# Pair 0's ScalarE and VectorE order, conv2 by halves, and the last output block in two parts

**Profiler page.** One profiled execution on the slowest core, in us unless ns is written; L12 is line 12 of the kernel. 1 busy time (PEld: TensorE's weight loads), 2 busy tenths in 40 slices (PEclk: granted clock), 3 DMA queues, 4 the chain that ended last, 5 costly groups with the idle time before them and its releaser, 6 DMA issues.

```text
span 2021.6 us, 24266 instructions
## 1 busy us (share of the span) xinstructions
PE 2010.1 (99%) x8842; PEld 1658.3 (82%) x8842; DVE 1501.6 (74%) x2124; ACT 1211.3 (60%) x1737; POOL 2.2 (0%) x11
## 2 busy tenths in 40 slices
PE   9999999999999999999999999999999999999999
PEld 6788888888888888888888888888888888888887
DVE  6977686686876867868668678686686876866864
ACT  5755655656556565566566555565656556565554
POOL 0000000000000000000000000000000000000000
PEclk9999999999999999999999999999999999999999
DMA  9876969869599797997999998988969779697685
GB/s 209 98 129 77 117 91 114 120 73 142 74 104 126 68 131 90 98 139 56 124 97 101 131 76 107 101 109 108 103 93 99 133 84 113 90 121 111 78 63 84
DMA packets 1069576, 211.39 MB, mean 105 GB/s; under 512 B 1065360, under 2 KB 1069456, under 8 KB 1069456
## 3 DMA queue, kind: packets, MB, share of 16 engines
q1 hardware_dynamic: 1069312, 209.78, 91.4%
q10 hardware_dynamic: 144, 0.05, 0.0%
HBM read 107.00 MB, written 102.76 MB: 104 GB/s over the span
## 4 chain that ended last, share of the span: by engine, by line
PE 95%; DVE 2%; SPq 1%; ACT 1%; DMA 0%; issue 0%; DVEq 0%; ACTq 0%
PE o_ps L330 17%; PE o_ps L332 17%; PE o_ps L331 17%; PE w_ps L313 8%; PE w_ps L315 8%; PE w_ps L314 8%; PE z_ps L313 6%; PE z_ps L315 6%; PE z_ps L314 6%; DVE yd L706 1%; SPq L229 0%; SPq L240 0%; DVE q_lo L646 0%; DVE yd L673 0%; DMA w_raw<-w_dram 0%
## 5 line engine op out<-in xcount | busy, mean ns | idle before, releaser
L706 DVE SCALAR_TENSOR_TENSOR yd<-yd,params 128x448 f32<-128x448 f32 (+2 forms) x1176 | 645.3, 615 | 0.0
L330 PE MATMUL o_ps<-q_hi,w_hi 128*128 128x512 f32 x1568 | 610.2, 389 | 0.6 <-DVE q_lo L712 0.5
L332 PE MATMUL o_ps<-q_hi,w_lo 128*128 128x512 f32 x1568 | 610.0, 389 | 0.0
L331 PE MATMUL o_ps<-q_lo,w_hi 128*128 128x512 f32 x1568 | 610.0, 389 | 0.0
L646 DVE TENSOR_TENSOR q_lo<-yd,q_hi 128x1024 fp32r<-128x1024 f32 x192 | 232.8, 1224 | 319.5 <-ACT q_hi L414 319.5
L500 ACT ACTIVATE xs<-o_ps 128x512 f32<-128x512 f32 x392 | 230.0, 587 | 228.6 <-PE o_ps L332 228.1
L414 ACT ACTIVATE q_hi<-yd 128x1024 fp32r<-128x1024 f32 x192 | 200.0, 1053 | 261.4 <-DVE yd L673 179.8
L330 PEld LDWEIGHTS o_ps<-q_hi,w_hi 128*128 128x128 f32 x1568 | 294.3, 188 | 62.5 <-DVE q_lo L712 0.9
L332 PEld LDWEIGHTS o_ps<-q_hi,w_lo 128*128 128x128 f32 x1568 | 294.3, 188 | 61.1
L331 PEld LDWEIGHTS o_ps<-q_lo,w_hi 128*128 128x128 f32 x1568 | 294.3, 188 | 61.0
L313 PE MATMUL w_ps<-q_hi,wc_hi 128*128 128x512 f32 x768 | 299.2, 390 | 4.0 <-DVE q_lo L646 4.0
(11 more groups left out here) (46 smaller groups left out, 1320.6 us busy)
## 6 DMA issues: line engine op xcount, KB each, us to landing
xs<-x_dram SPq DMA_DIRECT2D x272, 256.0 KB, 5.2
out_dram<-xs SPq DMA_DIRECT2D x272, 256.0 KB, 6.4
xs<-x_dram SPq DMA_DIRECT2D x16, 240.0 KB, 4.1
out_dram<-xs SPq DMA_DIRECT2D x16, 240.0 KB, 6.1
xs<-x_dram SPq DMA_DIRECT2D x16, 224.0 KB, 4.0
out_dram<-xs SPq DMA_DIRECT2D x16, 224.0 KB, 8.1
xs<-x_dram SPq DMA_DIRECT2D x16, 208.0 KB, 4.1
out_dram<-xs SPq DMA_DIRECT2D x16, 208.0 KB, 6.1
```

Source lines behind the costliest of these rows:

```text
L330: nc.tensor.matmul(o, hi, q_hi[:, n % 2, j, :], start=False, stop=False, skip_group_check=True)
L331: nc.tensor.matmul(o, hi, q_lo[:, n % 2, j, :], start=False, stop=False, skip_group_check=True)
L332: last = nc.tensor.matmul(o, lo, q_hi[:, n % 2, j, :], start=False, stop=(j == MB - 1), skip_group_check=True)
L706: nc.vector.scalar_tensor_tensor(d, yd[:, Y_OF[q], c, of], taps[:, m, tap:tap + 1], d, ALU.mult, ALU.add).then_inc(sides_done[q], 1)
```

**Timings so far.**

| what | value |
|---|---|
| time, median of 3 (range) | 2023.47 us (2023.25 to 2023.57) |
| profiled execution: its own time, its span | 2023.35 us, 2021.6 us |
| TensorE matmuls (PE): busy | 2010.1 us, 99% |
| VectorE (DVE), ScalarE (ACT): busy | 1501.6 us (74%), 1211.3 us (60%) |
| chain of work that ended last | PE 95%, DVE 2%, SPq 1%, ACT 1% |
| one matmul of 512 columns | lasts 0.39 us, the next starts 0.23 us after it |
| granted clock of TensorE | 1.00 in every stretch of the first 200 us |

**Reference program.**

```python
y = jnp.einsum('nchw,oc->nohw', x, w1[:, :, 0, 0]) + b1[None, :, None, None]
z = y.reshape(B, T, IC, H, W).transpose(0, 3, 4, 2, 1).reshape(B * H * W, IC, T, 1)
out = _dwconv_t(z, wb1, bb1) + _dwconv_t(z, wb2, bb2) + _dwconv_t(z, wb3, bb3) + _dwconv_t(z, wb4, bb4)
out = out.reshape(B, H, W, IC, T).transpose(0, 4, 3, 1, 2).reshape(BT, IC, H, W)
out = jnp.einsum('nihw,oi->nohw', out, w2[:, :, 0, 0]) + b2[None, :, None, None]
return x + out
```

**Change tried.** In pair 0, y21 goes to the buffer D12 and y22 to Y_B, so y22 no longer waits for the D11 taps; these taps move behind S1_T1's split, the last two into pair 1. ScalarE's order in pair 0 is changed. conv2 of units 1 and 47 now goes over blocks 0 to 3 with the first half of d, then with the second, then blocks 4 to 7, as unit 0's did already. The last output block of the last unit is computed, read and stored in two halves of 256 columns. The core of the diff:

```diff
+        last_ps = o_ps[OB - 1], o_ps[0]
...
-        Y_OF = {D11: Y_A, D21: Y_B, D22: Y_A, D12: Y_C}
+        def y_of(p, q):
+            if p == 0:
+                return {D11: Y_A, D21: D12, D22: Y_B, D12: Y_C}[q]
+            return {D11: Y_A, D21: Y_B, D22: Y_A, D12: Y_C}[q]
...
...
# SyncE, last unit
+            for k in range(KB - 1):
+                store_block(u, k)
+            (clip, s, n, of), = pieces(u)
+            for h in range(2):
+                sp.wait_ge(last_read, h + 1)
+                t = slice(h * T // 2, (h + 1) * T // 2)
+                sp.dma_start(out_v[clip, :, t, KB - 1, s:s + n],
+                             xs[:, u % RING, KB - 1, t, of:of + n]).then_inc(last_stored, 16)
...
# TensorE
+            def conv2_by_halves(u):
+                conv2(u, 0, OB, 0, MH)
+                conv2(u, 0, OB, MH, MB)
+                conv2(u, OB, KB)
+            def last_block():
+                u, k = UNITS - 1, KB - 1
+                n = operand_of_d(u)
+                for h in range(2):
+                    pe.wait_ge(*((o_seeded, KB * u + k + 1), (last_seeded, 1))[h])
+                    cols = slice(h * COLS // 2, (h + 1) * COLS // 2)
+                    o = last_ps[h][:, cols]
+                    for j in range(MB):
+                        hi, lo = w2_hi[:, j, k, :], w2_lo[:, j, k, :]
+                        qh, ql = q_hi[:, n % 2, j, cols], q_lo[:, n % 2, j, cols]
+                        nc.tensor.matmul(o, hi, qh, start=False, stop=False, skip_group_check=True)
+                        nc.tensor.matmul(o, hi, ql, start=False, stop=False, skip_group_check=True)
+                        last = nc.tensor.matmul(o, lo, qh, start=False, stop=(j == MB - 1), skip_group_check=True)
+                    last.then_inc(last_done, 1)
...
-                    conv2(a(p - 1))
+                    if p == 1:
+                        conv2_by_halves(a(p - 1))
+                    else:
+                        conv2(a(p - 1))
...
-            conv2(a(PAIRS - 1))
-            conv2(b(PAIRS - 1))
+            conv2_by_halves(a(PAIRS - 1))
+            conv2(b(PAIRS - 1), 0, KB - 1)
+            last_block()
...
# ScalarE: begin_y11 of pair 1 waits for D11's taps instead of D22's; begin_y22
-                act.wait_ge(sides_done[D11], SIDES * turn(D11, p + 1))
-                begin(Y_A, c, w_ps, MH, y22_begun)
+                if p == 0:
+                    act.wait_ge(sides_done[D21], SIDES)
+                else:
+                    act.wait_ge(sides_done[D11], SIDES * turn(D11, p + 1))
+                begin(y_of(p, D22), c, w_ps, MH, y22_begun)
...
-            split_w2(0)
             for c in range(MH):
                 first_y_of(1, c)
             for c in range(MH):
                 act.wait_ge(first_y, MH + c + 1)
-                center(D21, c)
-                split_x(operand_of(0, A12_B21), a(0), 1, c)
+                center(-1, D21, c)
+            split_x(operand_of(0, A12_B21), a(0), 1, 0)
+            split_x(operand_of(0, A12_B21), a(0), 1, 1)
+            split_w2(0)
+            split_d(0, 0)
+            split_d(0, 1)
+            seed(0, 0)
+            seed(0, 1)
             split_w2(1)
-            for k in range(OB):
-                seed(0, k)
+            seed(0, 2)
+            seed(0, 3)
...
                 take_out(ua, 5)
-                if p == 0:
-                    split_sum(S4_B22, S4, 4)
-                take_out(ua, 6)
# pair 0 only
+                    split_t(p, S2_T2, 0)
+                    split_t(p, S2_T2, 1)
+                    take_out(ua, 6)
+                    take_out(ua, 7)
+                    split_sum(S4_B22, S4, 4)
                     split_t(p, A22_T4, 0)
                     split_t(p, A22_T4, 1)
                 begin_y22(p, 0)
...
+            x_last = x_of(UNITS - 1, KB - 1, KB)[:, 0, :]
+            for k in range(KB - 1):
                 take_out(b(PAIRS - 1), k)
+                if k == OB:
+                    act.wait_ge(o_read, KB * (UNITS - 1) + k + 1)
+                    nc.scalar.activation(last_ps[1][:, COLS // 2:COLS], x_last[:, COLS // 2:COLS], ACT.Identity,
+                                         bias=b2_t[:, KB - 1:KB]).then_inc(last_seeded, 1)
+            for h in range(2):
+                act.wait_ge(last_done, h + 1)
+                cols = slice(h * COLS // 2, (h + 1) * COLS // 2)
+                nc.scalar.activation(x_last[:, cols], last_ps[h][:, cols], ACT.Copy).then_inc(last_read, 1)
...
# VectorE
             side(-1, D11, 5)
+            side(-1, D21, 0)
+            split_x(0, A12_B21, 0)
+            split_x(0, A12_B21, 1)
             split_w2(0)
-            split_x(0, A12_B21, 0)
-            side(-1, D21, 0)
-            split_x(0, A12_B21, 1)
-            side(-1, D21, 1)
             split_d(0, 0)
             split_d(0, 1)
+            side(-1, D21, 1)
...
+                if p == 1:
+                    side(p - 1, D11, 4)
+                    side(p - 1, D11, 5)
+                    split_d(ua, 0)
+                    split_d(ua, 1)
+                    side(p - 1, D21, 0)
+                    side(p - 1, D21, 1)
...
-                side(p, D11, 0)
-                side(p, D11, 1)
-                side(p, D11, 2)
+                    side(p, D11, 0)
+                    side(p, D11, 1)
+                    side(p, D11, 2)
                 if first:
                     split_t(p, S2_T2, 0)
                     split_t(p, S2_T2, 1)
-                    side(p, D11, 3)
                     sum_t(p, A22_T4, 0)
                     sum_t(p, A22_T4, 1)
-                    side(p, D11, 4)
-                    side(p, D11, 5)
...
+                if first:
+                    split_sum(S4_B22, S4)
+                    side(p, D11, 0)
                 add_y21(p, 0)
                 split_x(p, S4_B22, 0)
                 add_y21(p, 1)
                 split_x(p, S4_B22, 1)
-                if first:
-                    split_sum(S4_B22, S4)
-                side(p, D21, 0)
+                side(p, D11 if first else D21, 1 if first else 0)
...
-                side(p, D21, 1)
+                if first:
+                    side(p, D11, 2)
+                    side(p, D11, 3)
+                else:
+                    side(p, D21, 1)
```

More of the change, by code:

```diff
@@ L167, in bottleneck_kernel @@
         o_read = sem("o_read")
+        last_seeded = sem("last_seeded")
+        last_done = sem("last_done")
+        last_read = sem("last_read")
+        last_stored = sem("last_stored")
         zeros_ready = sem("zeros_ready")
         o_seeded = sem("o_seeded")
-        Y_OF = {D11: Y_A, D21: Y_B, D22: Y_A, D12: Y_C}
+        def y_of(p, q):
+            if p == 0:
+                return {D11: Y_A, D21: D12, D22: Y_B, D12: Y_C}[q]
+            return {D11: Y_A, D21: Y_B, D22: Y_A, D12: Y_C}[q]
         M_OF = {D11: 0, D21: MH, D22: MH, D12: 0}
@@ L230, in load, with store_block @@
                                      x_v[clip, :, :, k, s:s + n]).then_inc(x_loaded[u % RING][j], 16)
+            def store_block(u, k):
+                sp.wait_ge(o_read, KB * u + k + 1)
+                for clip, s, n, of in pieces(u):
+                    sp.dma_start(out_v[clip, :, :, k, s:s + n],
+                                 xs[:, u % RING, k, :, of:of + n]).then_inc(out_stored[u % RING][k // 2], 16)
             def store(u, j):
                 for k in (2 * j, 2 * j + 1):
[L234 to L237, removed]
+                    store_block(u, k)
             def load_w1(n):
@@ L267, in _ @@
                 load(3, j)
-            for u in range(UNITS):
+            for u in range(UNITS - 1):
                 for j in range(KB // 2):
@@ L275, in _ @@
                         load(u + RING, j)
+            u = UNITS - 1
+            for k in range(KB - 1):
+                store_block(u, k)
+            (clip, s, n, of), = pieces(u)
[4 more added lines that the diff above has]
+                             xs[:, u % RING, KB - 1, t, of:of + n]).then_inc(last_stored, 16)
             for u in range(UNITS - RING, UNITS):
                 for j in range(KB // 2):
-                    sp.wait_ge(out_stored[u % RING][j], 16 * moved(u))
+                    short = u == UNITS - 1 and j == KB // 2 - 1
+                    sp.wait_ge(out_stored[u % RING][j], 16 * (moved(u) - (1 if short else 0)))
+            sp.wait_ge(last_stored, 32)
         @block.gpsimd
@@ L370, in _ @@
                     of_pair(A12_B21, w_ps, None, 0)
-                    conv2(0, 0, OB, 0, MH)
-                    conv2(0, 0, OB, MH, MB)
-                    conv2(0, OB, KB)
+                    conv2_by_halves(0)
                 else:
@@ L437, in begin_y11 @@
                 act.wait_ge(product_done, MH * product_of(p, A11_B11) + c + 1)
-                if p == 0:
-                    act.wait_ge(sides_done[D11], SIDES)
+                if p < 2:
+                    act.wait_ge(sides_done[D11], SIDES * turn(D11, p))
                 else:
@@ L445, in begin_y22 @@
```

(73 more changed lines are left out.)

**Effect.** About level: a run takes 0.27% less time than it did.

The changed kernel takes 2018.05 us (median of ten, 2017.47 to 2018.46) against 2023.45 us of the kernel before beside it (median of ten): 5.4 us less, a ratio of 0.9973 with a 95% interval of 0.9964 to 0.9982. The profiled execution took 2017.59 us, its span 2015.8 us.

The account below looks back on a forecast made before the run. The prediction took TensorE to bound the kernel, so only its stops or the time behind its last matmul could yield gains. It summed 4.5 + 0.7 = 5.2 us off 2023.47, about 2018.3 us, range 2016.0 to 2021.0.

Parts of the forecast that it names:

- The stops of pair 0: TensorE's waits in pair 0, 5.6 us in all, are removed; with the pipeline drains of four stops worth about 6.6 us.
- Late taps make TensorE wait in pair 1: In pair 1, taps that are later, not fewer, cause a new TensorE stop of about 2 us, leaving 4.5 us.
- One stop of about 2 us, before the second half of S3_T3: In pair 1, TensorE wants that half at 123.4 but VectorE has it ready at 125.3: about 2 us taken back.
- VectorE ready at 125.3, so that 4.5 us remain: At S3_T3 of pair 1, VectorE gains only its earlier idle time, 1.4 us, so 4.5 of 6.6 us remain.
- 0.7 us from the halves in unit 47: In the last conv2 of an odd unit, the halves remove a 0.45 us wait and one drain, 0.7 us together.
- The halved last block, counted as nothing: At the end, perhaps 0.8 us saved on last read and store; weight loads of 24 matmuls may cost about as much.
- The main term: The gain kept from pair 0's removed stops after the new stop in pair 1: 4.5 us.

**Why the prediction was right, and where its terms were off.**

The cause of the 5.4 us is TensorE's time in pair 0. It stood still there four times, 5.6 us by the waits, and after the change not once, so that it was 7.0 us ahead at conv2 of unit 1 (106.89 before, 99.86 after). How much of that lasts is set by VectorE, which is idle for only 3.8 us from 32 us to S3_T3 of pair 1 and hands TensorE the second half of that operand at 124.66: 5.3 us are left there, 5.2 at unit 47. The end of the kernel adds the rest.

Point by point:

- **The stops of pair 0, foretold as 6.6 us with the time that the pipeline takes to empty and fill again.** Measured 7.0. Two parts of the change make it. With all taps of pair 0 put back in their old places, and the rest of the change left in, TensorE reached conv2 of unit 1 at 103.58, 3.3 us ahead of before; the late taps brought 3.86 more (99.72 on the same chip, where the changed kernel reached it 0.14 us sooner than in its first profile). With ScalarE's first split of w2 put back ahead of the second product's operand, where it waits for the load, 2.9 us of the gain are lost (conv2 of unit 47 at 1970.58 instead of 1967.64).
- **Late taps make TensorE wait in pair 1.** This was right, and is what keeps 7.0 from being the gain. With twelve taps of pair 1 cut to 64 columns (about 4 us less for VectorE) both stops there vanished and conv2 of unit 47 came 1.9 us earlier; with all taps back they vanished too. The late taps, 3.86 us in pair 0, are worth 1.96 us in the end (2018.59 against 2016.63 us on one chip).
- **One stop of about 2 us, before the second half of S3_T3.** There were two, 0.57 and 0.67 us, together 1.9 us of TensorE's time with their restarts. The first was not foreseen: the seed of an output block stands in ScalarE's order behind the center of y11, and this behind VectorE's sum. A wait for ScalarE that was VectorE's. By the trace it does not change the sum, as TensorE has to wait until 124.66 either way.
- **VectorE ready at 125.3, so that 4.5 us remain.** This is the term that was off: VectorE was ready at 124.66, since it won back 2.0 us of idle time (126.67 to 124.66) and not 1.4. Its busy time up to there is the same in both traces (108.8 us); its waits between 32 and 41 us, 3.0 us before, are nearly gone, and a new one of 1.00 us, for ScalarE's rounding of A22_T4's operand, takes part of that back. The term measured 5.2 us at unit 47.
- **0.7 us from the halves in unit 47.** Its stop of 0.45 us is gone, and conv2 of the last unit begins 22.04 us behind that of unit 47 instead of 22.78: 0.7 us, as foretold. With the last block, which takes 0.15 us longer, TensorE gained 0.6 us from the start of conv2 of unit 47 to the end of its last matmul.
- **The halved last block, counted as nothing,** because about 0.8 us won on the last read and store would be lost again on the weight loads. That it came to about nothing is luck, as neither size held. Weight loads don't hold the 24 half matmuls: they start 0.12 us apart, though a load is recorded as 0.19 us. The Trainium skill ("TensorE: Matmul & The Clock Gate", sections "LDWEIGHTS (loading the stationary operand)" and "Step-by-step: what each phase is for") gives a load as its columns / 1.2 in ns and says that a load can be pulled ahead of matmuls in flight; the estimate by that page is 107 ns for 128 columns. The trace agrees as far as the loads start 0.12 us apart too, though its record of one load, 0.19 us, is longer than that estimate. The read is 0.22 us shorter, but no shorter store is seen: the span ends 3.5 us after the read, 3.3 before, and 3.2 to 3.9 in four other kernels with the halved store.

The sum: 5.2 + 0.6 + 0.2 - 0.2 = 5.8 us in the two profiled executions, 5.4 by the medians, 5.2 foretold. The main term was short by 0.7 us. That the medians still came within 0.2 us of the forecast is in part luck: the profiled execution of the changed kernel was one of its faster ones (2017.59 us, median 2018.05).

Unit 1's halves belong to the late taps: with conv2 of unit 1 undivided again, TensorE waits 2.8 us in it for the second half of d, and is 1.2 us later at unit 47.

Left open: how far each part's share would hold without the others, as each was undone alone; what unit 47's halves, the halved last block and the buffers do by themselves, as none of them was undone (the figures of the end are read from the two traces); and why the changed kernel gained 6.6 us on the second chip (2016.63 against 2023.26) and 5.4 beside its first measurement. Its trace there ends 0.8 us earlier, of which 0.6 lie behind the last read (2.9 us instead of 3.5); the kernel before was not profiled on that chip, and the intervals of the two ratios overlap.

**What to carry to other kernels.**

When the bound engine stands still in a start-up stage, removing its stops wins their time only up to the next point where a second engine, busy without a gap, must hand it something: look for that point, and take the gain as the slack there plus the idle time that the second engine wins back (here 3.3 us, from 126.67 to 130.0, and 2.0: 5.3 of 7.0 us). Work moved later is not free until that engine has real idle time (here 3.2 us behind the split that ends at 124.66), and an experiment that puts such work back must put all of it back, or the waits that stay will mislead.

**What the runs showed of the hardware.**

Matmuls of 256 columns (fp32r operands) follow each other every 0.12 us, close to half of the 0.227 us of 512 columns, with a weight load for each. A stop costs TensorE more than its recorded wait: the two of pair 1, 1.24 us by the waits, took 1.9 us. Halving the last store from 256 KB to 128 KB did not bring the end of the span closer to the end of the last read (3.5 us against 3.3; 3.2 to 3.9 in four other kernels with halved stores). The same program ended 0.6 us sooner behind its last read on a second chip, where its 256 KB stores landed in 5.1 us (median) against 6.4.
